# A ring of expert weights, partition-first scratch rows, and other turns for attention and the second routing in a two-pass MoE kernel

### Which function is being tuned?

```python
x = x + 0.5 * ffn(layernorm(x))
x = x + attn(layernorm(x))
x = x + 0.5 * ffn(layernorm(x))

# ffn: scores = softmax(xf @ gate_w.T); sel = top_k(scores + expert_bias, 2)
#      rows sorted by expert, each row scaled by its score
h = silu(xe @ w1[e]) * (xe @ w3[e])
out = out + h @ w2[e] * m
# and each token's two rows are added up

# attn: q, k rotated by position, Q = relu(q), K = relu(k)
kv_cumsum = cumsum(einsum('blhd,blhm->blhdm', K, v), axis=1)
k_cumsum = cumsum(K, axis=1)
out = (Q . kv_cumsum) / (Q . k_cumsum + EPS) @ wo
```

### What does the change do?

The up weights are no longer resident: SyncE loads w1 and w3 of each tile's expert into a ring of four (`w_up`), padded to 384 columns. The up product takes the weights as the stationary operand in six matmuls of 128x128, and gives hidden x rows, so that no transpose of `hid` is left; the gathered rows are transposed alone (`xs_t`, ring of three). The down product of tile i-1 runs in turn i (before: of tile i-2), and a loop has one turn less. The scratch rows are laid out with the partition first, so direct transfers move 2 KB or 4 KB a partition in one piece. Gathers run four tiles ahead instead of six. Combine and attention begin at turn NT+1+3 of loop 0 (before NT+2+5) and at turn 4 of loop 1 (before turn 0), and all stages must fit into the loops. The rest of the diff (names of semaphores, offsets of tables) is left out.

```diff
@@ -39,7 +39,9 @@
 VW = HD + 1
 LN_EPS, DEN_EPS, THETA = 1e-5, 1e-6, 10000.0
 RING = 8
-LEAD = 6
+LEAD = 4
+XT_RING = 3
+W_RING = 4
 PAIRS = TOPK * TB
 ROWS_ID = PAIRS * P
@@ -67,8 +69,8 @@
         "experts": np.broadcast_to(np.arange(E), (P, E)),
         "tiles": np.broadcast_to(np.arange(NT), (P, NT)),
         "lanes": np.broadcast_to(r, (P, P)),
-        "lane": r[:, None],
-        "pair": np.broadcast_to(np.arange(PAIRS).reshape(TB, TOPK).T.reshape(-1) - PAIRS, (P, PAIRS)),
+        "row_tile": (r[:, None] * PAIRS) // P - PAIRS,
+        "row_lane": (r[:, None] * PAIRS) % P + np.arange(PAIRS).reshape(TB, TOPK).T.reshape(-1)[None, :],
         "empty": ROWS_ID + np.arange(NT)[None, :] * P + r[:, None],
     }
@@ -93,9 +95,7 @@
 CHOOSE_A, CHOOSE_B, CHOOSE_C, PLACE_A, PLACE_B, PLACE_C, PLACE_D, PLACE_E = range(8)
 STAGES = ROUTE + PLACE_E + 1
 ALONE = (NORMALISE_2,)
-SECOND = 0
-AHEAD = 1
-BACK = 5
+BACK = 3
 
 
@@ -126,7 +126,7 @@
                 order.append(("stage", b, k))
 
     def turns(r, beside):
-        for i in range(-2, RUN + 2):
+        for i in range(-2, RUN + 1):
             order.append(("hidden", r, i - 1))
             for step in beside.get((i, 1), ()):
@@ -154,22 +154,16 @@
     fetch(LEAD)
 
     beside = {(2 + k, 1): [lambda k=k: route(1, k)] for k in range(CHOOSE_B, PLACE_E + 1)}
-    k = attention(0, COMBINE, beside, range(NT + 2 + BACK, RUN + 2))
+    k = attention(0, COMBINE, beside, range(NT + 1 + BACK, RUN + 1))
     turns(0, beside)
 
-    begun = COMBINE
-    while k < STAGES:
-        stages(0, k, k + 1)
-        if k == NORMALISE_2B:
-            stages(1, COMBINE, COMBINE + AHEAD)
-            begun = COMBINE + AHEAD
-        k += 1
+    assert k == STAGES
     fetch(RUN + LEAD)
 
     beside = {}
-    attention(1, begun, beside, range(SECOND, NT))
+    assert attention(1, COMBINE, beside, range(1 + BACK, NT)) == STAGES
     for g in range(GROUPS):
-        beside[NT + 2 + BACK + g, 1] = [lambda g=g: order.append(("combine", BATCH, g))]
+        beside[NT + 1 + BACK + g, 1] = [lambda g=g: order.append(("combine", BATCH, g))]
     turns(1, beside)
     order.extend(("combine", BATCH + 1, g) for g in range(GROUPS))
@@ -202,7 +196,8 @@
 
     rows_scr, y_scr = ([nc.dram_tensor(f"{n}_scr{b}", [ROWS_ID + tiles * P, D], F32).ap() for b in range(BATCH)]
                        for n, tiles in (("rows", 1), ("y", NT)))
-    rows_tok, y_tok = ([a[0:ROWS_ID].rearrange("(t k p) d -> p t k d", k=TOPK, p=P) for a in scr] for scr in (rows_scr, y_scr))
+    rows_tok, y_tok = ([a[0:ROWS_ID].rearrange("(p r) d -> p (r d)", p=P) for a in scr] for scr in (rows_scr, y_scr))
+    TW = TOPK * D
     x_tok = x.rearrange("b (t p) d -> b p t d", p=P)
     out_tok = out.rearrange("b (t p) d -> b p t d", p=P)
@@ -221,8 +216,7 @@
         cos = c_["cos"].rearrange("p (c k) -> p c k", k=HD)
         sin = c_["sin"].rearrange("p (c k) -> p c k", k=HD)
         x_sb = sb("x_sb", [P, BATCH, TB, D])
-        w1_sb = sb("w1_sb", [P, E, HID])
-        w3_sb = sb("w3_sb", [P, E, HID])
+        w_up = sb("w_up", [P, W_RING, 2, HC * P])
         w2_sb = sb("w2_sb", [P, E, HC, D])
         wqkv = sb("wqkv", [P, 3 * D])
@@ -371,8 +360,8 @@
                 b = s % BATCH
                 sp.wait_ge(y_out[b], 16 * NT * (s // BATCH + 1))
                 for i in range(GROUPS):
-                    sp.dma_start(back[:, b, i * TG:(i + 1) * TG], y_tok[b][:, i * TG:(i + 1) * TG]
-                                 ).then_inc(y_back[b][i], 16)
+                    sp.dma_start(back[:, b, i * TG:(i + 1) * TG].rearrange("p t k d -> p (t k d)"),
+                                 y_tok[b][:, i * TG * TW:(i + 1) * TG * TW]).then_inc(y_back[b][i], 16)
 
             def store_out(b):
                 for i in range(GROUPS):
@@ -380,9 +369,28 @@
                     sp.dma_start(out_tok[b][:, i * TG:(i + 1) * TG, :],
                                  x_sb[:, b, i * TG:(i + 1) * TG]).then_inc(S["out_st"], 16)
 
-            load_back(0)
-            load_back(1)
-            load_back(2)
+            def load_weights(n):
+
+                s, j = divmod(n, NT)
+                if j == 0:
+                    sp.wait_ge(S["expert_ok"], s + 1)
+                e = sp.value_load(expert_i[0:1, s % BATCH, j:j + 1], min_val=0, max_val=E - 1)
+                wait_from(sp, S["up3_ok"], n - W_RING + 1)
+                for i, w in enumerate((w1, w3)):
+                    sp.dma_start(w_up[:, n % W_RING, i, 0:HID], w[bass.ds(e, 1), :, :].rearrange("e d h -> d (e h)")
+                                 ).then_inc(w_in[n % W_RING], 16)
+
+            def weights(n0, n1):
+                for n in range(n0, n1):
+                    load_weights(n)
+
+            done = 0
+            for s in range(3):
+                at = (s + 1) * NT + BACK + W_RING
+                weights(done, at)
+                load_back(s)
+                done = at
+            weights(done, 2 * RUN)
             store_out(0)
             load_back(3)
@@ -429,9 +436,9 @@
                                      y_sb[:, b, j, :], None).then_inc(y_out[b], 16)
 
             def turn(r, i):
-                if i >= 3:
-                    spread_y(r * RUN + i - 3)
-                if i == RUN + 1:
+                if i >= 2:
+                    spread_y(r * RUN + i - 2)
+                if i == RUN:
                     spread_y(r * RUN + RUN - 1)
 
@@ -549,52 +556,50 @@
             def up(r, i):
                 n = r * RUN + i
                 if n == 0:
-                    pe.wait_ge(S["up_w_in"], 32)
                     pe.wait_ge(S["down_w_in"], 16 * HC)
+                    pe.wait_ge(S["up_w_pad"], 1)
                 if 0 <= i < RUN:
 
                     s, j = divmod(n, NT)
                     if j == 0:
                         pe.wait_ge(S["expert_ok"], s + 1)
                         load_expert(i, n)
-                    pe.wait_ge(S["turn_ok"], turns_done(r, i - 2))
-                    for up_bank, w, done, free in ((UP1, w1_sb, "up1_ok", "silu_ok"), (UP3, w3_sb, "up3_ok", "hid_ok")):
+                    pe.wait_ge(S["xt_ok"], n + 1)
+                    pe.wait_ge(w_in[n % W_RING], 32 * (n // W_RING + 1))
+                    for up_bank, w, done, free in ((UP1, 0, "up1_ok", "silu_ok"), (UP3, 1, "up3_ok", "hid_ok")):
                         wait_from(pe, S[free], n)
-                        pe.matmul(up_bank[:, 0:HID], turned[:, i % 2, HC * P:], w[:, bass.ds(expert[i], 1), :],
-                                  start=True, stop=True).then_inc(S[done], 1)
+                        for c in range(HC):
+                            ins = pe.matmul(up_bank[:, c * P:(c + 1) * P], w_up[:, n % W_RING, w, c * P:(c + 1) * P],
+                                            xs_t[:, n % XT_RING, :], start=True, stop=True)
+                        ins.then_inc(S[done], 1)
 
             def load_expert(i, n):
                 s, j = divmod(n, NT)
                 expert[i] = pe.value_load(expert_i[0:1, s % BATCH, j:j + 1], min_val=0, max_val=E - 1)
 
+            def turn_x(m):
+
+                pe.wait_ge(xs_in[m % RING], 16 * (m // RING + 1))
+                wait_from(pe, S["xt_ok"], m)
+                pe.transpose(XT[:, 0:P], xs[:, m % RING, :], ident).then_inc(S["xt_tr"], 1)
+
             def down(r, i):
                 n = r * RUN + i
-                if 0 <= i - 2:
-
-                    if n == 2:
+                if i + 2 < RUN:
+                    turn_x(n + 2)
+                if 0 <= i - 1:
+
+                    if n == 1:
                         pe.wait_ge(S["shifted_ok"], 2)
-                    pe.wait_ge(S["turn_ok"], turns_done(r, i - 1))
-                    wait_from(pe, S["ysb_ok"], n - 2)
+                    pe.wait_ge(S["hid_ok"], n)
+                    wait_from(pe, S["ysb_ok"], n - 1)
                     wait_from(pe, S["past_ok"], used["parts"])
-                    used["y"] = n - 1
+                    used["y"] = n
                     for c in range(HC):
                         k = P if c < HC - 1 else HLAST
-                        ins = pe.matmul(YT[:, 0:D], turned[0:k, (i - 1) % 2, c * P:(c + 1) * P],
-                                        w2_sb[0:k, bass.ds(expert[i - 2], 1), c, :], start=c == 0, stop=c == HC - 1)
+                        ins = pe.matmul(YT[:, 0:D], hid[0:k, (n - 1) % 2, c * P:(c + 1) * P],
+                                        w2_sb[0:k, bass.ds(expert[i - 1], 1), c, :], start=c == 0, stop=c == HC - 1)
                     ins.then_inc(S["y_ok"], 1)
-                if i <= RUN:
-
-                    last_turn = turns_done(r, i - 1) if i > -2 else turns_done(r - 1, RUN)
-                    wait_from(pe, S["turn_ok"], last_turn)
-                    if i + 2 < RUN:
-                        m = n + 2
-                        pe.wait_ge(xs_in[m % RING], 16 * (m // RING + 1))
-                        ins = pe.transpose(TURN[:, HC * P:], xs[:, m % RING, :], ident)
-                    if i >= 1:
```

(59 more changed lines are left out.)

### What did one profiled run look like?

How to read it: one execution, slowest core, us unless ns; L and a number is a source line. 1 busy time by engine, 2 the same in 40 slices (tenths; PEclk the granted TensorE clock), 3 DMA queues, 4 the chain that set the end, 5 groups by cost and what they waited for, 6 DMA issues and landing times.

```text
span 403.6 us, 6628 instructions
## 1 busy us (share of the span) xinstructions
PE 319.8 (79%) x1789; PEld 244.3 (61%) x1789; DVE 227.2 (56%) x814; ACT 174.2 (43%) x433; POOL 247.7 (61%) x253
## 2 busy tenths in 40 slices
PE   0832999999967999987851879999787899999960
PEld 0721678888845766655630566767466587887750
DVE  2793575222373799895595449898846822432213
ACT  1251476555533333333660332333236656555540
POOL 1304677777786787882326477787854277777750
PEclk9999999999988999999995799999998999999995
DMA  7952133111330010000026000000011411622115
GB/s 213 343 113 78 47 99 106 54 54 52 116 83 20 27 26 15 26 15 20 15 87 181 22 13 20 21 20 15 26 34 34 125 46 54 181 81 54 54 40 162
DMA packets 33089, 28.14 MB, mean 70 GB/s; under 512 B 3864, under 2 KB 29984, under 8 KB 33056
## 3 DMA queue, kind: packets, MB, share of 16 engines
q0 software_dynamic: 5888, 12.07, 10.5%
q1 hardware_dynamic: 18848, 11.46, 10.4%
q10 hardware_dynamic: 8320, 4.19, 3.7%
HBM read 16.31 MB, written 11.40 MB: 69 GB/s over the span
## 4 chain that ended last, share of the span: by engine, by line
PE 56%; POOL 15%; DVE 9%; DMA 7%; issue 6%; ACT 5%; SPq 0%; ACTq 0%; POOLq 0%; DVEq 0%
PE bank L563 21%; PE bank L582 14%; POOL kv L451 7%; PE bank L596 6%; PE bank L627 6%; POOL xs L420 4%; POOL y_scr L428 4%; DMA xs<-rows_scr,row_from 3%; PE bank L592 3%; PE bank L512 2%; ACT rows L736 2%; DVE at_lane L970 2%; DMA consts_sb<-consts 1%; PE bank L521 1%; ACT turned L762 1%
## 5 line engine op out<-in xcount | busy, mean ns | idle before, releaser
L563 PE MATMUL bank<-w_sb,turned 128*128 x368 | 132.9, 485 | 6.0 <-ACT silu L749 3.3
L428 POOL DMA_INDIRECT y_scr<-y_sb,row_i x92 | 91.4, 994 | 48.9 <-ACT y_sb L756 32.1
L420 POOL DMA_INDIRECT xs<-rows_scr,row_from x92 | 89.4, 972 | 50.7 <-issue 22.9
L997 DVE TENSOR_TENSOR hid<-silu,bank 128x352 f32<-128x352 f32 x92 | 47.7, 518 | 99.6 <-PE bank L563 96.5
L582 PEld LDWEIGHTS bank<-w_sb,turned 128*128 128x128 f32 x552 | 75.0, 194 | 23.4 <-issue 8.8
L563 PEld LDWEIGHTS bank<-w_sb,turned 128*128 128x128 f32 x368 | 65.9, 198 | 35.5 <-issue 14.5
L582 PE MATMUL bank<-w_sb,turned 128*128 x552 | 79.3, 280 | 6.6 <-ACT turned L762 4.4
L762 ACT ACTIVATE turned<-bank 128x512 f32<-128x512 f32 (+2 forms) x98 | 55.9, 571 | 36.0 <-PE bank L592 19.8
L749 ACT ACTIVATE silu<-bank 128x352 f32<-128x352 f32 x92 | 42.6, 463 | 30.6 <-PE bank L563 26.8
L756 ACT ACTIVATE y_sb<-bank 128x128 f32<-128x128 f32 x92 | 25.4, 276 | 65.9 <-PE bank L582 65.0
L596 PE MATMUL bank<-consts_sb,hid 128*128 128x128 f32 x276 | 46.4, 278 | 0.0
(11 more groups left out here) (102 smaller groups left out, 316.6 us busy)
## 6 DMA issues: line engine op xcount, KB each, us to landing
rows_scr<-rows ACTq DMA_DIRECT2D x8, 512.0 KB, 3.2
back<-y_scr SPq DMA_DIRECT2D x16, 256.0 KB, 3.4
w_sb<-in_L_ffn_w_dram SPq DMA_DIRECT2D x2, 1408.0 KB, 10.6
xs<-rows_scr,row_from POOLq DMA_INDIRECT x92, 2.5
y_scr<-y_sb,row_i POOLq DMA_INDIRECT x92, 2.3
x_sb<-in_L_attn_x_dram SPq DMA_DIRECT2D x4, 256.0 KB, 4.3
w_sb<-in_L_ffn_w_dram SPq DMA_DIRECT2D x2, 512.0 KB, 11.2
out_dram<-x_sb SPq DMA_DIRECT2D x8, 128.0 KB
```

The costliest lines, as they stand in the source:

```text
L420: g.indirect_dma_start(xs[:, n % RING, :], None, rows_scr[b], bass.IndirectOffsetOnAxis(ap=row_from[:, b, j:j + 1], axis=0)).then_inc(xs_i ...
L428: g.indirect_dma_start(y_scr[b], bass.IndirectOffsetOnAxis(ap=row_i[:, b, j:j + 1], axis=0), y_sb[:, b, j, :], None).then_inc(y_out[b], 16)
L563: pe.matmul(up_bank[:, 0:HID], turned[:, i % 2, HC * P:], w[:, bass.ds(expert[i], 1), :], start=True, stop=True).then_inc(S[done], 1)
L997: v.tensor_tensor(hid[:, i % 2, 0:HID], silu[:, i % 2, :], UP3[:, 0:HID], ALU.mult).then_inc(S["hid_ok"], 1)
```

### What were the times without the change?

| | |
|---|---|
| median of 3 runs | 405.83 us (405.42 to 407.03) |
| the profiled execution's own time | 405.44 us |
| its span in the profile | 403.6 us |
| busy: TensorE matmul, weight load | 319.8 us (79%), 244.3 us (61%) |
| busy: VectorE, ScalarE, GpSimd | 227.2 us (56%), 174.2 us (43%), 247.7 us (61%) |
| moved by DMA | 28.14 MB |
| w1 and w3, two loads of 1408 KB | 10.6 us from issue to landing (median) |

### What happened to the run time?

New time over old: 1.0426, so slower.

The changed kernel takes 422.58 us (median of 4 runs, 421.84 to 423.02); the kernel before took 405.62 us in the same comparison. The ratio is 1.0426 (95% interval 1.0383 to 1.047): it is 17 us slower. The profiled span is 421.0 us against 403.6 us. (In the table of stretches ahead of the prediction the last number of the row 230 to 310 us is wrong: the trace has 13 finished tiles there, not 16. Nothing was worked out from it.)

A forecast was written before the change was run, and what follows sets the result against it. TensorE (2.3 us a tile) and GpSimd (2.45 us) were taken to set the pace. The terms -6.5 - 2 - 7 - 2 - 1 + 3 gave -15.5 us, so 390 us, range 378 to 403.

The forecast's parts named there:

- The cheaper tile: Some 36 turns beside attention: TensorE needs 2.12 us a tile instead of 2.30, giving 6.5 us.
- GpSimd's floor: Other 56 turns: GpSimd's scatters and gathers, 2.45 us a tile, hold the pace, so only 2 us gained.
- Attention three turns sooner: Between the loops: attention and routing start three turns earlier, three more tiles lie over the bare chain, 7 us gained.
- a late routing at tile 23 of the second loop: Part of the strongest other way: the later second half waits for its routing there; 5 us at the joints.
- The weight stream: 360 KB of weights a tile fits but lengthens gathers; with two turns less before returned rows are read, 3 us lost.
- Drains and packets: One turn less in each drain, with a copy hop less, gives 2 us; longer packets give 1 us.
- The forecast's worst case: Stream lengthens every scatter, gather and returned load, second routing late: 0.25 us on 92 turns, 415 us; slower given 0.08.

### Why was the prediction wrong?

The forecast was 390 us, 15.5 us faster; the kernel took 422.58 us, 17 us slower. The main cause of the outcome is that three things done around the new tile cost about 21 us: the stream of weights, gathers four tiles ahead instead of six, and the other turns for attention and routing. The new form of the tile, with longer packets and shorter drains, gives back only 4. With the weight stream off (the ring is filled once, and later tiles multiply by what lies in it) and gathers six ahead again the changed kernel took 408.7 us, 13.9 us less than the 422.6 of the change; with the turns of attention and routing put back as well it took 401.6 us, another 7.1 less, and that is 4 us below the 405.2 us of the kernel before (ratio 0.989, 0.983 to 0.995). Singly, the stream off gave 7.4 us, the longer lead 9.2 us, and the turns put back 1.6 us, which is not resolved.

**The cheaper tile: right in size, worth nothing in the half where it was counted.** The forecast had 2.12 us on TensorE instead of 2.30 for a tile, and wherever nothing waits the tiles come 2.12 us apart. It then counted 6.5 us for 36 turns beside attention, because it read the stretch of tiles with attention as mostly the chain of TensorE. That was misread. From 110 to 210 us TensorE has 43% of the chain of waits, and in the steady turns from 140 to 180 us it has 29% and GpSimd 62%. Chain by line in the kernel before, 140 to 180 us:

```profile
by line: POOL kv L451 32.9%; PE bank L627 17.4%; POOL y_scr L428 15.3%; POOL xs L420 13.4%; PE bank L582 8.9%; issue 8.7%; PE bank L592 1.7%; PE bank L663 1.4%; PE bank L596 0.7%; POOLq L193 0.3%
```

The up product (L563) is not on it, and the transposes of `hid` (L596) are 0.7% of it: what the change makes cheaper is not what such a turn waits for. It took 6.84 us before and takes 6.84 us now (from one tile's `hid`, the product that VectorE makes once a tile, to the next, tiles 34 to 36). The same 40 us, before and after (stretch, PE, PEld, DVE, ACT and POOL busy, granted clock, DMA share, GB/s), and TensorE's wait for GpSimd's `kv` in them (us in total, times, longest):

```profile
140.00:180.00 40.00, 36.30 (x183) 26.42 (x182) 36.34 (x97) 13.89 (x41) 31.99 (x31) 1.00 0.08 21
PE bank L627 <- POOL kv L451: 3.0, 6, 0.9
```

```profile
140.00:180.00 40.00, 35.59 (x216) 29.37 (x216) 37.97 (x97) 11.69 (x42) 32.02 (x31) 1.00 0.23 67
PE bank L632 <- POOL kv L458: 3.7, 6, 1.2
```

TensorE is busy 0.7 us less and waits 0.7 us longer for `kv`. GpSimd waits in its turn for VectorE's `by_cos` (6.6 us before, 6.1 after), and VectorE for TensorE's attention product (2.7 and 1.1 us), so these turns go round a loop of three engines through the attention. Which piece of the loop sets the 6.84 us is not shown: VectorE is the fullest engine after (37.97 of 40 us), but its work grew by 1.6 us in this stretch without a longer turn. With the stream off, six gathers ahead and the old turns, tiles 25 to 69 took 235.2 us, against 232.5 in the kernel before, so no gain there either. The step that failed is this term: 6.5 us forecast, none measured.

**GpSimd's floor: seen, then left out of the sum.** The forecast put GpSimd at 2.45 us a tile and gave the 56 plain tiles only 2 us for that reason. In place of this gain the changed kernel lost 5.9 us up to tile 25 of the first loop and 5.1 us over the last 22 tiles. The floor was real and a little higher: with the stream off the chain reads 0.99 + 0.30 + 0.97 + 0.30 us for scatter and gather, 2.57 us a tile (30.9 us for twelve). Before, TensorE needed 2.30 us and GpSimd fell behind too, but a lead of six gathers covered it over the 20 tiles of a plain stretch. A lead of four did not; with six put back alone, ten tiles in a row came every 2.12 to 2.22 us and the kernel took 413.4 us. The shorter lead (LEAD = 4) stood in the diff, and the forecast's sum has no term for it: a term put at nothing, worth 9.2 us alone. The Trainium skill, page "DMA: Bandwidth & Descriptors", section "SWDGE vs HWDGE vs iDMA", says that for DMAs issued from GpSimd a software loop on that engine computes the descriptors. That agrees with an engine that is busy 0.97 to 1.01 us for each indirect DMA of 128 rows, stream or not.

**Attention three turns sooner: no gain.** The forecast counted 3 x 2.4 = 7 us, since three more tiles would lie over the second routing. But a turn is not a time. The first combine needs the last scatter of batch 0, and GpSimd's pace decides when that is. It began at 109.7 us before, at 109.7 us with the stream off, at 109.7 us with six gathers ahead, and at 113.5 us in the changed kernel, where another thing held it: on SyncE the load of the returned rows stood behind the weights of tile 29, which wait for the up product of tile 25, so it was issued at 108.4 us (105.8 with the stream off, 105.9 with six ahead), and it took 5.2 us to land. The expert numbers of the second routing were ready at 213.8 us before and 215.2 us after, and with stream and lead out of the way tile 46 came at 224.24 us with the new turns and at 224.30 us with the old. Tiles were only moved from before the wait for the returned rows to behind it: the turn that holds the first combine took 10.3 us with the new turns and 6.3 us with the old, and the joint took 11.6 instead of 15.8 us. So 7 us were forecast, and none came.

**The other loop: the cost of the turns.** Attention of batch 1 begins at turn 4 of the second loop instead of turn 0, and its routing ends later. The forecast named this (a late routing at tile 23 of the second loop) only as the way it might fail; its sum has no term for it. With stream and lead put right, tiles 46 to 69 took 119.0 us with the new turns and 110.1 with the old. Of these 8.9 us, 5.6 are the turn in which the gather of tile 69 is awaited (7.16 against 1.58 us for the turn that ends the routing), because the row numbers are ready at 333.0 us instead of 321.2 and no tile is left in stock; the rest is the wait for the returned rows of batch 1 (2.2 us more than a plain turn) and slower tiles at the start of the loop. Later 2.9 us came back; that GpSimd caught up during the wait is the likely reason, and no run shows it.

**The weight stream: priced at 3 us, measured 7.4 to 8.7.** That the transfers fit was right: a DMA share of 0.70 from 60 to 110 us, after 0.25. With the stream off in the changed kernel 7.4 us came back; added to the kernel before it cost 8.7 us. What it did was lengthen landings: at the median 3.0 us for a gather and 5.1 us for a load of returned rows, against 2.6 and 3.9 us in the same kernel with the stream off. The Trainium skill, page "Trainium Kernel Development and Optimization", section "Key Constraints", says that DMAs of the SyncE, ScalarE and GpSimd queues run on the same 16 engines and interleave; this trace agrees, as the gathers that GpSimd issued landed later while SyncE's stream ran (those 3.0 against 2.6 us). And it did something that no bandwidth figure shows: on SyncE the loads of returned rows stand in order behind weight loads that wait for turns, or for a routing, of their own, and that each take SyncE time to issue (eight took 5.5 to 6.0 us). With the stream alone added, the kernel before took 414.5 us, though the plain tiles of the first loop kept their pace: the load of batch 1's rows was issued at 223.0 us instead of 214.0, and 6.3 us of the loss lie at that one tile. In the changed kernel the same load was issued at 234.2 us, only after the up product of the third tile of the second loop, and 4.5 us later the combine began.

**Drains and packets.** Forecast at 3 us together. From the last tile to the end it took 13.8 us instead of 16.1, so 2.3 us; the two parts were not taken apart. With stream, lead and turns put right the spans differed by 3.0 us: this last piece gave 2.4 us, the plain stretches 3.3 us (tile 0 to 25 with what is ahead of it, and 69 to 91), and the tiles beside attention and routing took back 2.7 us.

**The other side.** The forecast's worst case, 415 us, named the right mechanisms (longer landings, late second routing) and gave all slower ends 8 in 100. What it lacked was a lead of four against a GpSimd already at 2.45 us a tile, and a load queued behind loads; both could be read in the diff beside GpSimd's busy times.

What stays open is the price of the order on SyncE in the changed kernel. With the stream off SyncE still waited in that order, and the rows of batch 1 were still asked for only at 227.8 us, 4.2 us after tile 46 (4.9 us with the stream), so the 7.4 us hold the transfers and their issue and nearly nothing of this wait. A run with the returned rows on another queue was not made. Nor is the clock's part separated. The granted clock was 0.943 over the span, 0.956 before, and it fell to the lower of its two levels (1.2 GHz) after TensorE had waited: it was 0.50 from 223 to 229 us, after the wait at the joint, and there the up product of one tile took 2.90 us instead of 1.34. Some of what is counted under a wait is this.

### What carries over to other kernels?

A stage moved to an earlier turn starts earlier only if what it waits for does: follow its input back to the engine that makes it, here GpSimd's scatters, and take that time, not the turn's number. Before a lookahead is cut, compare the pace of the engine that fills it with the pace of the one that empties it, and count how many tiles the difference takes to use up the stock. A stream added to a queue costs its waits as well as its bytes: look at what stands behind it in program order.

### What was not expected of the hardware?

- GpSimd put 0.30 us of issue between indirect DMAs that follow one another with nothing to wait for, on every one of a long row, so 1.27 to 1.30 us each for 0.97 to 0.99 us busy.
- With DMA share at 0.70 the gathers' median landing rose only from 2.5 to 3.2 us (60 to 110 us), but single ones took 5.0 us there and up to 6.4 us over the span.
- SyncE needed 5.5 us to issue eight loads of 176 KB with four reads of an expert number between them (6.0 us in the kernel before with the stream added), with nothing to wait for: about 1.4 us for each tile's two loads, beside TensorE's 2.12 us a tile. A load behind them starts that much later.
- Six matmuls of 128 x 128 with their weight loads took 1.34 us where nothing waited, against 1.19 us for two products of 352 columns: TensorE's busy total fell by 1.1 us only (319.8 to 318.7) while its weight loads rose from 244.3 to 283.2 us.
